# Sliding-window attention in a six-layer second stage: V held stationary in P times V, P normalised before it is transposed, V projected in wide blocks

## What was changed

P times V now holds V stationary (128 keys by 64) and moves the transposed P (160 and 128 queries); its result is already the transposed attention output, so the transposes of `ao` and the small products with `vp` go. The row sums come from the exponentials (`accum_out`), VectorE takes their reciprocals, and GpSimd scales P in four instructions ahead of the transposes. V is projected in four blocks of 512 columns of a sequence, each in three float32r products, instead of one pair of float32 products in each step. The norms' guard moves behind ScalarE, which reads and writes the norms' PSUM bank; `kr` moves from GpSimd to VectorE; casts and shifts move from VectorE to ScalarE, the subtractions and `fh` to GpSimd. LayerNorm's centring becomes one product, and its gain and bias go into W1 and b1 once a layer.

```diff
 TensorE
-                    for t in range(TQ):
-                        last = mm(NV[:, t * P:(t + 1) * P], xs[:, odd, t * P:(t + 1) * P], wv[:, p * P:(p + 1) * P],
-                                  start=True, stop=True)
...
                 if present(p, 4, k0, k1):
-                    pe.wait_ge(p_ready, G - 3 + FIRST)
+                    pe.wait_ge(sc_ready, G - 3 + FIRST)
...
+                if k0 and p in VSTEP:          # VSTEP = (1, 2, 5, 6), after the scores
...
+                    mm(TT[:, :], xh[:, odd, ts], wvr[:, ws], start=True, stop=False)
+                    mm(TT[:, :], xr[:, odd, ts], wvh[:, ws], start=False, stop=False)
+                    mm(TT[:, :], xh[:, odd, ts], wvh[:, ws], start=False, stop=True).then_inc(v_done, 1)
...
                     for i in range(HPC):
-                        mm(o[:, HPC + i, :], pt[:, par, (2 + i) * P:(3 + i) * P], vs[:, c, 1, i, :],
-                           start=(i == 0), stop=False)
-                        mm(o[0:WIN, HPC + i, :], ptp[:, par, i, :], vp[:, c, i, :], start=False, stop=False)
+                        mm(OO[i * HD:(i + 1) * HD, 0:KB], vs[:, 0, c, i, :], pt[:, par, i, 0, :],
+                           start=True, stop=False, skip_group_check=True)
                     for i in range(HPC):
-                        last = mm(o[:, i, :], pt[:, par, i * P:(i + 1) * P], vs[:, c, 0, i, :],
-                                  start=False, stop=(i == HPC - 1))
+                        last = mm(OO[i * HD:(i + 1) * HD, P:T], vs[:, 1, c, i, :], pt[:, par, i, 1, 0:P],
+                                  start=False, stop=True, skip_group_check=True)
...
-                    for t in range(TQ):
-                        last = nc.tensor.transpose(TT[:, t * P:(t + 1) * P], ao[:, (p - 5) % 2, t, :], ident)
...
 VectorE, in the order of the step
-                    v.tensor_scalar(ng[:, :], NV[:, 0:T + 4], NORM_GUARD, None, ALU.max).then_inc(guard_ready, 1)
+                if present(p, 3, k0, k1):
+
+                    dve.wait_ge(p_ready, G - 2 + FIRST)
...
+                    v.reciprocal(rec[:, (p - 3) % 2, :], psum[:, (p - 3) % 2, :]).then_inc(rec_ready, 1)
                 if k0:
...
                     v.tensor_tensor(qkc[:, p % 2, :], qk[:, :], cosw[:, :], ALU.mult).then_inc(qkc_ready, 1)
                     v.stream_shuffle(qkx[:, p % 2, :], qk[:, :], SWAP).then_inc(qkx_ready, 1)
+                if present(p, 1, k0, k1):
...
+                    v.scalar_tensor_tensor(kr[:, par, :], NV[:, 0:T], NORM_MAX, qkr[:, par, T:2 * T],
+                                           ALU.min, ALU.mult).then_inc(kr_ready, 1)
+                    v.tensor_scalar(rq[:, par, :], NV[:, T:T + 4], NORM_MAX, None, ALU.min).then_inc(rq_ready, 1)
...
+                    v.tensor_reduce(nm[:, 0:2], SS[:, :, 0:P], AX, ALU.max, negate=True)
+                    v.tensor_reduce(nm[:, 2:4], SS[:, :, P:SPAN], AX, ALU.max, negate=True).then_inc(max_ready, 1)
...
+                    v.tensor_tensor(nb[:, par, :], nm, rq[:, par, :], ALU.mult).then_inc(nb_ready, 1)
...
 ScalarE
-                    a(lg[:, :], ng[:, :], ACT.Ln).then_inc(log2_ready, 1)
+                    a(lg[:, :], NV[:, 0:T + 4], ACT.Ln).then_inc(log2_ready, 1)
...
-                    a(rn[:, (p - 1) % 2, :], lg[:, :], ACT.Exp, scale=-0.5).then_inc(rn_ready, 1)
+                    a(NV[:, 0:T + 4], lg[:, :], ACT.Exp, scale=-0.5).then_inc(rn_ready, 1)
...
+                            last = a(pp[:, par, i, lo:hi], SS[:, i, lo:hi], ACT.Exp, bias=nb[:, par, k:k + 1],
+                                     scale=rq[:, par, k:k + 1], accum_out=psum[:, par, k:k + 1])
...
+                    a(aot[:, odd if p >= 4 else 1 - odd, c, :], OO[:, 0:T], ACT.Copy).then_inc(aot_ready, 1)
 GpSimd
-                    g.tensor_tensor(kr[:, par, :], qkr[:, par, T:2 * T], rn[:, par, 0:T], ALU.mult)\
-                        .then_inc(kr_ready, 1)
+                if present(p, 3, k0, k1):
+                    pool.wait_ge(rec_ready, G - 2 + FIRST)
                 if k0:
+                    pool.wait_ge(qkx_ready, G + 1 + FIRST)
+                    g.tensor_tensor(qks[:, p % 2, :], qkx[:, p % 2, :], sinw[:, :], ALU.mult).then_inc(qks_ready, 1)
+                if present(p, 3, k0, k1):
...
+                            last = g.tensor_scalar(pp[:, par, i, lo:hi], pp[:, par, i, lo:hi], rec[:, par, k:k + 1], 1.0,
+                                                   ALU.mult, ALU.mult)
+                    last.then_inc(sc_ready, 1)
...
                     g.tensor_tensor(qkr[:, par, :], qkc[:, par, :], qks[:, par, :], ALU.add).then_inc(qkr_ready, 1)
+                if k2 and p == 0:
+                    pool.wait_ge(nh_ready, n - 1 + FIRST)
+                    g.tensor_tensor(nr[:, :], xn[:, :], nh[:, :], ALU.subtract).then_inc(nr_ready, 1)
```

More of the change, by code:

```diff
@@ L53 @@
 V_BQ, V_BK, V_BV, V_BP, V_POS, V_N = 0, 4, 8, 9, 10, 11
-WCH = 3 * P
-WA_N = NCH * WCH + 4
+WCH = 2 * P
+W_V = NCH * WCH
+W_SC = W_V + NCH * P
+WA_N = W_SC + 4
+VH = NCH * P // 2
+VSTEP = (1, 2, 5, 6)
+B1_AT = 2 * P + 16
+NM_AT = SPAN + 32
 F_O = 0
@@ L131, in sequence_kernel @@
         kr = sb("kr", [P, 2, T])
-        ng = sb("ng", [P, T + 4])
         lg = sb("lg", [P, T + 4])
-        rn = sb("rn", [P, 2, T + 4])
-        nm = sb("nm", [P, 4])
+        rq = sb("rq", [P, 2, 4])
         nb = sb("nb", [P, 2, 4])
[L137 to L145, removed]
+        psum = sb("psum", [P, 2, 4])
+        rec = sb("rec", [P, 2, 4])
+        pp = sb("pp", [P, 2, HPC, SPAN])
+        pt = sb("pt", [P, 2, HPC, TQ, KB])
+        vs = sb("vs", [P, TQ, NCH, HPC, HD])
+        aot = sb("aot", [P, 2, NCH, T])
+        w1g = sb("w1g", [P, 2 * FC * P])
         w1h = sb("w1h", [P, 2 * FC * P], F32R)
         w1r = sb("w1r", [P, 2 * FC * P], F32R)
+        b1g = sb("b1g", [P, 2 * FC])
         nh = sb("nh", [P, T], F32R)
@@ L159, in bank @@
             return ctx.enter_context(nc.psum_tensor(name, [P, 512], F32))
-        QK0, QK1, NV, S0, S1, TT, OO, FF = [bank(n) for n in ("QK0", "QK1", "NV", "S0", "S1", "TT", "OO", "FF")]
+        QK0, QK1, NV, TT, OO, FF = [bank(n) for n in ("QK0", "QK1", "NV", "TT", "OO", "FF")]
+        SS = ctx.enter_context(nc.psum_tensor("SS", [P, 2, 512], F32))
+        S0, S1 = SS[:, 0, :], SS[:, 1, :]
         ident = cst[:, C_ID:C_ID + P]
         blk = cst[:, C_BLK:C_BLK + P]
+        cen = cst[:, C_CEN:C_CEN + P]
         pos_done = sem("pos_done")
@@ L252, in sequence_kernel @@
         bias0_ready = sem("bias0_ready")
+        low_ready = sem("low_ready")
+        vlow_ready = sem("vlow_ready")
+        xr_ready = sem("xr_ready")
         qks_ready = sem("qks_ready")
         qkr_ready = sem("qkr_ready")
-        kr_ready = sem("kr_ready")
+        sc_ready = sem("sc_ready")
+        nr_ready = sem("nr_ready")
+        w1r_ready = sem("w1r_ready")
+        fh_ready = sem("fh_ready")
         sinw_ready = sem("sinw_ready")
@@ L567, in step @@
                 if present(p, 4, k0, k1):
-                    pe.wait_ge(p_ready, G - 3 + FIRST)
-                    if present(p, 6, k0, k1):
-                        pe.wait_ge(aot_ready, G - 5 + FIRST)
-                    for t in range(TQ):
[L572 to L575, removed]
+                    pe.wait_ge(sc_ready, G - 3 + FIRST)
+                    pe.wait_ge(pt_ready, G - 4 + FIRST)
+                    if k0 and p - 1 in VSTEP:
+                        pe.wait_ge(v_ready, 4 * n + VSTEP.index(p - 1) + 1 + FIRST)
+                    for i in range(HPC):
+                        for t in range(TQ):
+                            k, at_key = TQ * i + t, KB * t
+                            last = nc.tensor.transpose(TT[:, k * P:(k + 1) * P],
+                                                       pp[:, p % 2, i, at_key:at_key + P], ident)
                     last.then_inc(t_done, 1)
-                if k1 and p == 6:
-                    pe.wait_ge(xs2_ready, n + FIRST)
-                    mm(FF[:, 0:T], mean_w[:, :], xs2[:, :], start=True, stop=True).then_inc(fmean_done, 1)
                 if present(p, 2, k0, k1):
@@ L623, in step @@
                 if k1 and p == 6:
+                    pe.wait_ge(xs2_ready, n + FIRST)
+                    mm(FF[:, 0:T], cen, xs2[:, :], start=True, stop=True).then_inc(cen_done, 1)
+                if k1 and p == 7:
                     pe.wait_ge(fdsq_ready, n + FIRST)
-                    mm(FF[:, 0:T], mean_w[:, :], dsq[:, :], start=True, stop=True).then_inc(fvar_done, 1)
+                    mm(FF[:, T:2 * T], mean_w[:, :], dsq[:, :], start=True, stop=True).then_inc(fvar_done, 1)
                 if k2 and p < 3:
                     up(n - 2, p)
[L630 to L636, removed]
-                        last = nc.tensor.transpose(TT[:, t * P:(t + 1) * P], ao[:, (p - 5) % 2, t, :], ident)
-                    last.then_inc(aot_done, 1)
+                if role == "second" and p == 6:
+                    pe.wait_ge(w1_in, l * 16 + 16)
```

(121 more changed lines are left out.)

272 lines of the change are left out of this document (101 added, 171 removed).

## The computation

```python
def attn_layer(x, Wqkv, qs, ksc, Wo):               # 16 heads of 64
    q, k, v = split(x @ Wqkv)
    q = rotary(l2norm(q) * qs); k = rotary(l2norm(k) * ksc)
    sim = q @ k.T * 8, masked to the own and previous 32-key window
    out = softmax(sim) @ v
    return out @ Wo

for i in range(6):
    x = attn_layer(shift_tokens(x), ...) + x
    x = ffn_layer(shift_tokens(x), ...) + x         # LayerNorm, W1, a * gelu(gate), W2
```

## Where the time went without the edit

| what | value |
|---|---|
| time, median of 3 runs | 6607.12 us (6588.32 to 6698.69) |
| profiled execution, span | 6718.8 us |
| TensorE busy (products) | 6422.6 us, 96% |
| VectorE / ScalarE / GpSimd busy | 72% / 54% / 38% |
| chain that ended last | TensorE 77%, VectorE 13%, issue 8%, ScalarE 1% |
| scores to exponentials in VectorE, `nb` of 128x4 | mean 625 ns |
| `ng`, 128x260 read from PSUM by VectorE | mean 427 ns |
| `kr`, 128x256 on GpSimd | mean 730 ns |
| output projection, 16 records in one piece of the chain | 3.51 us |

### Its profile

The page is one execution under the profiler, slowest core; times in us unless marked ns, Lnnn a source line. Parts: engine busy times, 40 slices in busy tenths (PEclk is TensorE's granted clock), DMA queues, the critical chain, the costliest instruction groups (busy, mean ns, idle before and its releaser), DMA issues.

```text
span 6718.8 us, 130332 instructions
## 1 busy us (share of the span) xinstructions
PE 6422.6 (96%) x42244; PEld 5278.9 (79%) x42244; DVE 4868.8 (72%) x11994; ACT 3655.3 (54%) x8465; POOL 2520.1 (38%) x2336
## 2 busy tenths in 40 slices
PE   9999999999999999999999999999999999999998
PEld 6777777778887788878887877878787878787886
DVE  3333333887788787887778887888888888878886
ACT  1222221566666665656666656666666666666665
POOL 0000000444444444444444444444444444444443
PEclk9999755999999999999999999999999999999998
DMA  1000000000000000000000000000000000000000
GB/s 49 0 0 0 0 0 0 11 1 0 0 1 17 2 0 0 0 1 18 1 0 0 1 17 1 0 0 0 1 18 1 0 0 1 8 1 0 0 0 13
DMA packets 8658, 28.12 MB, mean 4 GB/s; under 512 B 704, under 2 KB 5568, under 8 KB 7232
## 3 DMA queue, kind: packets, MB, share of 16 engines
q1 hardware_dynamic: 8256, 23.74, 1.0%
HBM read 21.64 MB, written 2.10 MB: 4 GB/s over the span
## 4 chain that ended last, share of the span: by engine, by line
PE 77%; DVE 13%; issue 8%; ACT 1%; DVEq 0%; ACTq 0%
PE OO L607 6%; PE OO L611 5%; PE FF L620 5%; PE NV L643 4%; PE TT L575 4%; PE OO L609 4%; PE S L591 4%; PE NV L557 3%; PE QK L551 3%; PE NV L645 3%; PE S L449 3%; PE S L448 3%; PE S L594 2%; PE S L588 2%; PE FF L563 2%
## 5 line engine op out<-in xcount | busy, mean ns | idle before, releaser
L1106 POOL TENSOR_TENSOR kr<-qkr,rn 128x256 f32<-128x256 f32 x768 | 560.4, 730 | 2875.1 <-issue 2507.4
L1054 ACT ACTIVATE pa<-S,nb,rn 128x128 f32<-128x128 f32 x1536 | 701.3, 457 | 1545.4 <-DVE nb L880 1544.3
L1116 POOL TENSOR_TENSOR qkr<-qkc,qks 128x512 f32<-128x512 f32 x768 | 980.0, 1276 | 69.2 <-PE S L594 10.7
L1112 POOL TENSOR_TENSOR qks<-qkx,sinw 128x512 f32<-128x512 f32 x768 | 981.0, 1277 | 38.3 <-DVE qkx L830 26.3
L1057 ACT ACTIVATE pb<-S,nb,rn 128x160 f32<-128x160 f32 x1536 | 741.5, 483 | 0.0
L829 DVE TENSOR_TENSOR qkc<-QK,cosw 128x512 f32<-128x512 f32 x768 | 530.0, 690 | 230.7 <-PE QK L553 225.1
L607 PE MATMUL OO<-vs,pt 128*128 128x65 f32 x3072 | 685.1, 305 | 1.4 <-ACT pt L1025 1.4
L817 DVE TENSOR_SCALAR ng<-NV 128x260 f32<-128x260 f32 x768 | 327.8, 427 | 445.0 <-PE NV L645 346.7
L607 PEld LDWEIGHTS OO<-vs,pt 128*128 128x128 f32 x3072 | 469.4, 193 | 213.9 <-issue 142.6
L557 PE MATMUL NV<-wv,xs 128*128 128x128 f32 x3072 | 510.0, 289 | 110.6 <-DVE ng L817 110.2
L1025 ACT ACTIVATE pt<-TT 128x512 f32<-128x512 f32 x768 | 458.5, 597 | 206.1 <-PE TT L575 186.1
(11 more groups left out here) (153 smaller groups left out, 16004.0 us busy)
## 6 DMA issues: line engine op xcount, KB each, us to landing
wa<-in_attn_w SPq DMA_DIRECT2D x6, 1538.0 KB, 6.8
wf<-in_ffn_w SPq DMA_DIRECT2D x6, 512.0 KB, 3.3
wf<-in_ffn_w SPq DMA_DIRECT2D x6, 388.0 KB, 2.9
stream<-in_x SPq DMA_DIRECT2D x4, 512.0 KB, 11.5
out_y<-skip SPq DMA_DIRECT2D x4, 512.0 KB, 3.7
toep<-in_toeplitz SPq DMA_DIRECT2D x1, 1536.0 KB, 10.0
wf<-in_ffn_w SPq DMA_DIRECT2D x6, 192.5 KB, 3.3
cst<-in_consts SPq DMA_DIRECT2D x1, 1120.5 KB, 6.7
```

What stands on the lines that cost most here:

```text
L1054: a(pa[:, par, i, :], sc[:, 0:P], ACT.Exp, bias=nb[:, par, k:k + 1], scale=rn[:, par, r:r + 1])
L1106: g.tensor_tensor(kr[:, par, :], qkr[:, par, T:2 * T], rn[:, par, 0:T], ALU.mult)\
L1112: g.tensor_tensor(qks[:, par, :], qkx[:, par, :], sinw[:, :], ALU.mult).then_inc(qks_ready, 1)
L1116: g.tensor_tensor(qkr[:, par, :], qkc[:, par, :], qks[:, par, :], ALU.add).then_inc(qkr_ready, 1)
```

## A guess before measuring

TensorE bounds the kernel before; a 5.6 us loop through VectorE and ScalarE was to take over, leaving about 2.7 us a sequence, 260 us over 96 sequences: 6350 us, 8 in 10 between 5950 and 6700.

## On the chip

Run time went up by 2.6%.

The changed kernel takes 6788.5 us (median of 4 runs, 6749.6 to 6830.1) where the kernel before takes 6633.1 us (4 runs): a ratio of 1.026, 95% interval 1.017 to 1.034. It is slower; whether by more than 2% the interval leaves open.

The account below looks back on a forecast made before the run.

Parts of the forecast that it names:

- What TensorE saves: TensorE's step: output transposes and 65-column products go, four V-stationary products come; about 1.2 us less, about 920 us over 768 steps.
- A loop through VectorE and ScalarE takes over at 5.6 us: Reciprocals through norms, reductions and exponentials, with hops of 0.4, replace TensorE as bound: 5.6 us, hardly under the plain 5.44.
- The up-projections hide in the slack, 2.7 us a sequence is left: TensorE hides up-projections and part of the output projection in slack: about 2.7 us a sequence of 58, 260 us in all.
- under 5 us in all: GpSimd's load: four scalings beside qks and qkr at 1.27 us, together under 5 us.
- The way to the other side: Accumulating exponentials and reciprocals held up by GpSimd lengthen the loop 0.7 us a step: about 6800 us; slower by over 2% 0.27.

## Afterwards

### Why the prediction was wrong

The prediction was 6350 us with a range of 5950 to 6700; the kernel takes 6788.5 us and is 2.6% slower.

**The main cause.** The change shortened TensorE's products, by 6.5 us a sequence (54.66 to 48.20), and opened new waits for TensorE of 8.2 us (2.32 to 10.55), where the feed-forward work goes from engine to engine or stands ahead of attention's work on ScalarE. 3.3 us lie in step 7 (LayerNorm's centring and variance products, placed later than before, hold up ScalarE), 1.7 in step 4 (`fh`, the product ahead of the down-projection, on GpSimd), 1.3 in step 3 (ScalarE's gelu table load ahead of `sq`, which TensorE's norm products need, and its other work ahead of the copy `pt`, which P times V needs) and 1.0 net in step 0 (`nr`, the subtraction ahead of the up-projections, on GpSimd). Behind the waits the granted clock fell to 0.5, for 1244 us of the second stage instead of 426. With LayerNorm's two products back at their places in step 6 the kernel took 6588 us; with that and `nr` back on VectorE 6365 us, 3% faster than the kernel before; with the waits only filled by spare products, and the clock thereby kept, 6509 us. So the saving was real, and the waits and the clock behind them ate it.

- **What TensorE saves: right in kind, smaller in sum.** About 1.2 us a step was forecast, 9.6 a sequence of eight steps. P times V with the transposes of the output went from 2.00 to 0.65 us. The sequence's products shortened by 6.5 us, and by 8.3 with LayerNorm's products put back, where less of the time ran at the low clock.
- **A loop through VectorE and ScalarE takes over at 5.6 us: wrong as a bound on every step.** Its terms were sized well (`kr`, the scaled K, 0.41 us; `nb`, the bias of the exponentials, 0.16), and steps 3 and 6 came out at 5.36 and 5.14 us, under the 5.6. Without the row sums, with four accumulator reads a step less in the loop, they stayed at 5.27 and 5.13 us and the kernel at 6807 us; only steps 2 and 5 shortened, by 0.44 and 0.35. In step 6 TensorE has no idle time: its own products fill the 5.14 us.
- **The up-projections hide in the slack, 2.7 us a sequence is left: the step that failed.** Slack in the average step says nothing of the hops from engine to engine. The prediction added up GpSimd's load, "under 5 us in all", and put the place of the moved instructions (`nr`, `fh`, the shift's casts) in their engine's program at nothing, without a reason. It did the same with LayerNorm's products, which the change moves as well, though the diff as shown is cut there: the centring product to the end of step 6 and the variance product from step 6 to step 7. Step 7 grew from 5.44 to 8.80 us, and with the two put back it took 4.89: ScalarE waits 1.56 us for the first and 1.76 us for the second, with the exponentials, and in step 7 `sq`, queued behind them.
- **The clock was left out.** In the kernel before 0.96 was granted from 1300 to 6500 us and TensorE waited 2.3 us a sequence; there too the low clock of the 72 sequences, 4.6 us in each, lies in steps 0 and 1, where 2.1 us of these waits are. With more waits 0.89 was granted, and 280 us came back when the waits were filled with spare products.
- **The way to the other side: the right time by luck.** 6800 us was named, by accumulating exponentials and by reciprocals held up by GpSimd, which were to lengthen the loop by 0.7 us a step. The run without the sums gained nothing, and the idle time before the reciprocals (146.5 us from 3000 to 3500 us) is put down to the exponentials for 124.9 and in no part to GpSimd. Nor does the sum give the time: 0.7 us in all 768 steps on top of the 6350 would be near 6890 us.

The spare products moved none of the work that TensorE waits for, so the clock's part is put at their 280 us. How the rest divides among the waits stays open, since taking a wait away also mends the clock. So does what the shift's casts on ScalarE cost: the wait at P times V in step 7 fell from 1.55 to 0.75 us with LayerNorm's products put back and the casts left where they are, and moving the casts alone was not tried. Nor were the centring and the variance product moved one by one in the changed kernel; in the kernel before, the variance product alone, moved to step 7, made that step 2.1 us longer and a sequence 0.9.

### What to carry to other kernels

When a change shortens the engine that bounds a software pipeline, price each hop to another engine by where it stands in that engine's program and what queues behind it, not by its duration: the product ahead of the down-projection took half as long on VectorE and came later, and LayerNorm's two products placed later cost 200 us. Then look at the granted clock of the stretches behind the new waits, since an engine that begins to wait may also begin to run slower. A table of the time per step of the pipeline, before and after, shows where to look for both; shares of busy time showed only that TensorE and VectorE had become less busy.

### What the runs showed of the hardware

- Waits of TensorE of 1.5 to 2.7 us a few times in a sequence of 58 us were followed, though not each time, by the low clock (0.89 granted on average from 1300 to 6500 us, where the kernel before has 0.96), and spare products in them brought it back to 0.98 (1300 to 6300 us) at a gain of 280 us.
- An exponential with an accumulator output is followed by a read of 0.20 us; it overlaps, and the next exponential starts about 0.09 us later than without (0.44 us apart instead of 0.35).
- With LayerNorm's products and `nr` put back, VectorE stands 5.0 us on average at the start of a pair of sequences and 2.1 in the second of the pair, without a reason among the profile's waits. In 35 of 36 such starts packets of the DMA queue of kind `instruction` move meanwhile, in none of the 36 others. The Trainium skill, Runtime: NRT & Kernel Launch (Instruction fetch mechanics), has a taken branch to a far target wait for a fetch of instructions. The packets fit that; no run here shows that VectorE waits for them.
